# A two-layer graph kernel: setup with x in seven pieces, five splitter comparisons, the scale at the projection's bank, turned blocks in pairs, first counts amid the projection

**Profile.** One profiled execution on the slowest core, in us unless ns is written; L12 is line 12 of the kernel. 1 busy time (PEld: TensorE's weight loads), 2 busy tenths in 40 slices (PEclk: granted clock), 3 DMA queues, 4 the chain that ended last, 5 costly groups with the idle time before them and its releaser, 6 DMA issues.

```text
span 2156.6 us, 37155 instructions
## 1 busy us (share of the span) xinstructions
PE 2060.1 (96%) x14122; PEld 1737.5 (81%) x14122; DVE 1575.4 (73%) x3193; ACT 1592.4 (74%) x3865; POOL 104.2 (5%) x98
## 2 busy tenths in 40 slices
PE   5779999999999999999999999996999999999997
PEld 4657888888888888888888888885888888888886
DVE  7689999999999999999999999998222222222222
ACT  3568988988988888889889889886655555555553
POOL 5120010010001000010000000002000000000000
PEclk9969999999999999999999999998999999999998
DMA  6022121121112111121121111106534433343330
GB/s 179 14 78 93 66 80 75 61 85 76 61 75 85 61 76 75 61 85 73 64 77 69 68 66 77 68 16 226 194 143 141 139 139 139 139 139 139 139 139 18
DMA packets 64562, 204.96 MB, mean 95 GB/s; under 512 B 11389, under 2 KB 50635, under 8 KB 51835
## 3 DMA queue, kind: packets, MB, share of 16 engines
q1 hardware_dynamic: 59899, 195.88, 24.5%
q0 software_dynamic: 2800, 5.33, 0.9%
q10 hardware_dynamic: 1680, 1.31, 0.4%
HBM read 110.99 MB, written 91.51 MB: 94 GB/s over the span
## 4 chain that ended last, share of the span: by engine, by line
PE 84%; DVE 10%; DMA 3%; ACT 2%; issue 1%; POOL 0%; DVEq 0%; SPq 0%; POOLq 0%; ACTq 0%
PE ps_a L1950 12%; PE ps_k L1950 12%; PE ps_q L1858 11%; PE ps_m L1858 11%; PE ps_a L1858 11%; PE ps_k L1858 10%; PE ps_o L1906 4%; PE ps_t L1850 3%; PE ps_o L1850 3%; PE ps_h L1879 3%; DVE tl L1447 2%; DVE tl L1453 2%; DVE ohk L1435 1%; DVE ohl L1432 1%; ACT Cr L1664 1%
## 5 line engine op out<-in xcount | busy, mean ns | idle before, releaser
L1671 ACT ACTIVATE tl<-tl,q 128x384 f32<-128x384 f32 (+1 forms) x833 | 502.9, 604 | 56.8 <-DVE tl L1447 55.1
L1447 DVE SCALAR_TENSOR_TENSOR tl<-K,q,K 128x384 f32<-128x384 f32 (+1 forms) x833 | 497.8, 598 | 41.2 <-ACT K L1688 21.5
L1453 DVE SCALAR_TENSOR_TENSOR tl<-tl,Cr 128x384 f32<-128x384 f32 (+1 forms) x833 | 446.8, 537 | 0.4 <-ACT tl L1671 0.4
L1680 ACT ACTIVATE djunk<-Cr 128x384 bf16<-128x384 bf16 (+1 forms) x833 | 427.3, 513 | 0.1
L1858 PE MATMUL ps_q<-hv,tl 128*128 128x257 f32 x1274 | 390.1, 389 | 8.1 <-DVE tl L1453 8.0
L1858 PE MATMUL ps_m<-hv,tl 128*128 128x257 f32 x1176 | 358.5, 387 | 3.9 <-DVE tl L1453 3.9
L1858 PE MATMUL ps_k<-hv,tl 128*128 128x257 f32 x1176 | 358.7, 388 | 3.7 <-DVE tl L1453 3.7
L1858 PE MATMUL ps_a<-hv,tl 128*128 128x257 f32 x1176 | 356.1, 385 | 2.7 <-DVE tl L1453 2.7
L1950 PE MATMUL ps_a<-halves,tur 128*128 128x512 f32 x1176 | 287.0, 396 | 0.9 <-DVE usum L1495 0.9
L1950 PE MATMUL ps_k<-halves,tur 128*128 128x512 f32 x1127 | 275.5, 397 | 0.0
L1664 ACT ACTIVATE Cr<-ps_t 128x392 bf16<-128x392 f32 x392 | 194.6, 497 | 109.1 <-PE ps_t L1850 100.2
(11 more groups left out here) (184 smaller groups left out, 1964.1 us busy)
## 6 DMA issues: line engine op xcount, KB each, us to landing
countd<-Cr SPq DMA_DIRECT2D x49, 1568.0 KB, 5.8
ctb<-countd SPq DMA_DIRECT2D x49, 1568.0 KB, 6.6
x1d<-dx SPq DMA_DIRECT2D x49, 128.0 KB, 1.8
ux<-x1d SPq DMA_DIRECT2D x49, 128.0 KB, 6.4
dx<-in_x SPq DMA_DIRECT2D x48, 128.0 KB, 2.1
out<-uy SPq DMA_DIRECT2D x48, 128.0 KB, 6.6
f_in<-x1d SPq DMA_DIRECT2D x9, 640.0 KB, 8.6
xa<-in_x SPq DMA_DIRECT2D x2, 1536.0 KB, 18.6
```

Source lines behind the costliest of these rows:

```text
L1447: V.scalar_tensor_tensor(out=tl[:, t % NT, 0:n * W], in0=K1[c % 2][:, 0:n * W], scalar=q8[:, u:u + 1], in1=K2[c % 2][:, 0:n * W], op0=ALU. ...
L1453: V.scalar_tensor_tensor(out=tile3(c, u), in0=tile3(c, u), scalar=1e30, in1=Cr[:, s0:s0 + n, u, :], op0=ALU.min, op1=ALU.mult).then_inc(Z[ ...
L1671: A.activation(tl[:, t % NT, 0:n], tl[:, t % NT, 0:n], ACT.Exp, bias=q2[:, u:u + 1]) \
L1680: A.activation(djunk[:, 0:n, :], Cr[:, s0:s0 + n, u, :], ACT.Copy, accum_out=deg_p[:, u, c:c + 1]) \
```

**Old kernel.**

- time, median of 3 runs: 2154.66 us (2154.41 to 2155.11)
- the profiled execution, its span: 2158.51 us, 2156.6 us
- busy share: TensorE, VectorE, ScalarE, GpSimd: 96%, 73%, 74%, 5%
- first turned block on TensorE; last `hv` row on VectorE: 31.9 us; 101.4 us
- one projected tile to the next on TensorE, where nothing stalls (74 to 99 us): 1.09 us
- flag written; first one-hot tile; last count bank copied: 107.3; 111.7; 131.7 us
- first tile of the sums on TensorE: 139.5 us
- granted clock, 80 to 100, 100 to 120, 120 to 140, 140 to 160, 160 to 200 us: 1.00, 0.66, 0.59, 0.90, 1.00

**Reference program.**

```python
h = jnp.maximum(_layernorm(x), 0.0)
# layer 0: attention over edges
h = h @ Wv + bv;  q = h @ wq + bq;  k = h @ wk + bk
c = leaky_relu(q[src] + k[dst], 0.2)
ex = jnp.exp(c - segment_max(c, dst)[dst])
x = x + segment_sum(h[src] * (ex / segment_sum(ex, dst)[dst])[:, None], dst)
# layer 1
h = jnp.maximum(_layernorm(x), 0.0)
t1 = h @ W1
msg = (t1[src] + h[src] * h[dst] @ W2) / sqrt(out_deg[src] * out_deg[dst])[:, None]
x = x + l2_normalize(leaky_relu(where(in_cnt > 0, t1 + segment_sum(msg, dst), 0) + b, 0.01))
```

**Patch.**

- Splitters stand at every 320th destination, compared in five rounds in place of ten; of the 320 destinations gathered behind each only every 16th is compared, and a start is then up to 15 places early (the check takes 113 edges in place of 128). The starts are worked out in two batches (4 and 21) in place of five, the second when VectorE reaches tile 44.
- x comes in seven pieces. ScalarE takes ReLU of 2x less twice the mean (in place), and VectorE applies the scale where it reads the projection's bank. GpSimd makes the variances, between its gathers.
- TensorE turns two blocks into one bank, ScalarE copies both at once; three buffers.
- One-hots, counts and copies of the first two destination tiles move ahead of the flag, in among tiles 32 to 48 of the projection. `steps`, which `levels` reads, are made ahead of the branch.

The diff, cut to its core:

```diff
-SPL = 160
-NSP = 10
+SPL = 320
+SUB = 16
+NS = SPL // SUB
+NSP = 5
 PSP = E // SPL // NSP
 NJ = 25
 NG = NJ * W
 KJ = 4
 NKB = -(-NJ // KJ)
-JB = 5
-XP = (0, 13, 25, 37, 49)
-STD_AT = (0, 4, 16, 28)
+FJ = (0, 4, 25)
+XP = (0, 4, 8, 16, 24, 32, 40, 49)
+NX = len(XP) - 1
+NPAIR = -(-NK // 2)
+FOUND_AT = (0, 0, 0, 7, 0, 9, 9)
+STATS_TO = 10
+BELOW_AT = (0, 2)
+BASE_AT, FOUND_U, IOTA_U, KEYS_U, STARTS_U = 4, 13, 14, 28, 44
+OH_U = (32, 35, 37, 39, 40, 42, 45, 46)
+STD_AT = (0, 1, 2, 8, 12, 16, 19)
+KEYS_P = 15
+BUILD_P = 17
...
-            sp.wait_ge(S["idx_made"], JB)
+            sp.wait_ge(S["idx_made"], 2)
...
+            def variances(n):
+                us, G = slice(XP[n], XP[n + 1]), nc.gpsimd
+                pool.wait_ge(S["stats_made"], n + 1)
+                dif, sq = v_dif[:, us].unsqueeze(2), v_sq[:, us].unsqueeze(2)
+                G.tensor_tensor(dif, v_stats[:, us, 1:2], v_stats[:, us, 4:5], ALU.subtract)
+                own_p(G.tensor_tensor(sq, v_stats[:, us, 2:3], v_stats[:, us, 5:6], ALU.add))
+                G.tensor_tensor(dif, dif, dif, ALU.mult)
+                own_p(G.tensor_scalar(sq, sq, 4.0 / D, 4e-5, ALU.mult, ALU.add))
+                G.tensor_tensor(v_var[:, us].unsqueeze(2), sq, dif, ALU.add).then_inc(S["var_made"], 1)
+
...
+            for n in range(NX):
+                if n == 3:
+                    pool.wait_ge(S["base_made"], 1)
+                for j in range(sum(FOUND_AT[0:n]), sum(FOUND_AT[0:n + 1])):
+                    find(j)
+                variances(n)
+                if n == 3:
+                    windows(0)
...
+            def base_of():
+                dve.wait_ge(S["below_used"], NSP)
+                own(V.tensor_scalar(gs[:, 0, 0:NJ], mx[:, 0:NJ], -1.0, 0.0, ALU.add, ALU.max))
+                own(V.tensor_scalar(gs[:, 1, 0:NJ], gs[:, 0, 0:NJ], float(SPL), None, ALU.mult))
+                V.tensor_copy(gs_i[:, 0, :], gs[:, 1, 0:NJ]).then_inc(S["base_made"], 1)
+
+            def stats(u0, u1):
+                for u in range(u0, min(u1, NK)):
+                    if u in XP:
+                        dve.wait_ge(S[f"xd_in{XP.index(u)}"], 32 if u == XP[NX - 1] else 16)
+                    ins = V.bn_stats(v_stats[:, u, :], xa[:, u, :])
+                    if u + 1 in XP:
+                        n = XP.index(u + 1) - 1
+                        us = slice(XP[n], XP[n + 1])
+                        ins.then_inc(S["stats_made"], 1)
+                        dve.wait_ge(S["stats_made"], n + 1)
+                        V.scalar_tensor_tensor(out=v_nmr[:, us].unsqueeze(2), in0=v_stats[:, us, 1:2], scalar=-1.0,
+                                               in1=v_stats[:, us, 4:5], op0=ALU.mult, op1=ALU.subtract) \
+                            .then_inc(S["nrm_made"], 1)
+
+            def rstd_of(n):
                 us = slice(XP[n], XP[n + 1])
                 dve.wait_ge(S["std_made"], n + 1)
                 own(V.reciprocal(v_rstd[:, us], v_rstd[:, us]))
 
...
-                js = slice(b * JB, b * JB + JB)
-                dve.wait_ge(S[f"found_in{b}"], 16 * JB)
-                own(V.tensor_tensor(found_f[:, js, :], found[:, js, :], over_slots(thc[:, js], JB, SPL), ALU.is_lt))
+                j0, j1 = FJ[b], FJ[b + 1]
+                js = slice(j0, j1)
+                dve.wait_ge(S[f"found_in{b}"], 16 * (j1 - j0))
+                own(V.tensor_tensor(found_f[:, js, :], found[:, js, :].rearrange("p j (s t) -> p j s t", t=SUB)[:, :, :, 0],
+                                    over_slots(thc[:, js], j1 - j0, NS), ALU.is_lt))
                 own(V.tensor_reduce(gs[:, 2, js], found_f[:, js, :], AX.X, ALU.add))
-                own(V.tensor_tensor(gs[:, 4, js], gs[:, 2, js], gs[:, 1, js], ALU.add))
+                own(V.scalar_tensor_tensor(out=gs[:, 3, js], in0=gs[:, 2, js], scalar=float(SUB), in1=gs[:, 1, js],
+                                           op0=ALU.mult, op1=ALU.add))
+                own(V.tensor_scalar(gs[:, 4, js], gs[:, 3, js], 1.0 - SUB, 0.0, ALU.add, ALU.max))
                 own(V.tensor_scalar(gs[:, 5, js], gs[:, 4, js], float(E - W), None, ALU.min))
                 V.tensor_copy(gs_i[:, 1, js], gs[:, 5, js]).then_inc(S["idx_made"], 1)
 
-            def rows_out(u0, u1):
-                for u in range(u0, u1):
-                    dve.wait_ge(S["proj"], u + 1)
-                    V.tensor_tensor(hv[:, u, :], acc[u % 4][:, 0:D + 2], bias_a[:], ALU.add).then_inc(S["hv_made"], 1)
+            def row_out(u):
+                dve.wait_ge(S["proj"], u + 1)
+                V.scalar_tensor_tensor(out=hv[:, u, :], in0=acc[u % 4][:, 0:D + 2], scalar=v_rstd[:, u:u + 1],
+                                       in1=bias_a[:], op0=ALU.mult, op1=ALU.add).then_inc(S["hv_made"], 1)
 
...
+            below_of(1)
+            stats(XP[1], XP[2])
+            below_of(2)
+            stats(XP[2], STATS_TO)
             dve.wait_ge(S["bias_made"], 1)
-            rows_out(0, 4)
-            starts(0)
-            norms(1)
-            rows_out(4, 10)
-            stats(2)
-            starts(1)
-            rows_out(10, 16)
-            norms(2)
-            stats(3)
-            starts(2)
-            rows_out(16, 22)
-            starts(3)
-            rows_out(22, 28)
-            norms(3)
-            rows_out(28, 32)
-            starts(4)
-            own(V.tensor_copy(io_lo[:], slot[:].unsqueeze(2).to_broadcast([W, W, 2])))
-            own(V.tensor_copy(io_key[:], io_ki[:]))
-            rows_out(32, 36)
-            window_keys(0)
-            rows_out(36, NK)
+            done = STATS_TO
+            for u in range(NK):
+                upto = 15 + 9 * u // 8
+                stats(done, upto)
+                done = max(done, upto)
+                if u in XP:
+                    rstd_of(XP.index(u))
+                if u in BELOW_AT:
+                    below_of(3 + BELOW_AT.index(u))
+                if u == BASE_AT:
+                    base_of()
+                if u == FOUND_U:
+                    starts(0)
+                if u == IOTA_U:
+                    dve.wait_ge(S["pool_iota"], 10)
+                    own(V.tensor_copy(io_key[:], io_ki[:]))
+                if u == KEYS_U:
+                    window_keys(0)
+                if u == STARTS_U:
+                    starts(1)
+                for n, at in enumerate(OH_U):
+                    if at == u:
+                        one_hots(n // BB, n % BB)
+                row_out(u)
...
+            own(V.tensor_scalar(lim[:, 1:2], lim[:, 1:2], -1.0, None, ALU.mult))
+            own(V.tensor_scalar(lev[:], slot[:, 0:LV], lim[:, 3:4], lim[:, 1:2], ALU.mult, ALU.add))
+            V.tensor_tensor(steps[:], lev[:].unsqueeze(1).to_broadcast([W, NK, LV]),
+                            qk[:, :, 0:1].to_broadcast([W, NK, LV]), ALU.is_le).then_inc(S["steps_made"], 1)
...
+            def normals(u0, u1):
+                for u in range(u0, min(u1, NK)):
+                    if u in XP:
+                        act.wait_ge(S["nrm_made"], XP.index(u) + 1)
+                    A.activation(xa[:, u, :], xa[:, u, :], ACT.Relu, bias=v_nmr[:, u:u + 1], scale=2.0) \
+                        .then_inc(S["ha_made"], 1)
+
+            def copy_pair(p):
+                n = 2 * min(2, NK - 2 * p)
+                act.wait_ge(S["hnT"], p + 1)
+                if p >= 3:
+                    act.wait_ge(S["proj"], 2 * p - 4)
+                A.activation(vT[p % 3][:, 0:n, :], ps_tt[p % 2][:, 0:n, :], ACT.Copy).then_inc(S["vT_made"], 1)
...
+            normals(0, 4)
+            for p in range(NPAIR):
+                copy_pair(p)
+                if p == 0:
+                    std(0)
+                normals(max(4, 2 * p + 4), 2 * p + 6)
+                for n in range(1, NX):
+                    if STD_AT[n] == p:
+                        std(n)
+                if p == KEYS_P + 1:
+                    copy_keys(0)
+                if p > BUILD_P:
+                    for m in range(BANK_G):
+                        copy_first(BANK_G * (p - 1 - BUILD_P) + m)
+            for m in range(BANK_G * (NPAIR - 1 - BUILD_P), FIRST):
+                copy_first(m)
...
+            def build_first(n):
+                pe.wait_ge(S["oh0_full"], n + 1)
+                for a in range(BANK_G):
+                    m = BANK_G * n + a
+                    if m >= 2:
+                        pe.wait_ge(S["cb0_read"], m - 1)
+                    for g in range(BANK_G):
+                        gi = a * BANK_G + g
+                        last = TE.matmul(cb0[m % 2][:, g * KW:(g + 1) * KW], ohl[n % 2][:, gi // 2, :, gi % 2],
+                                         ohk[n % 2][:, gi // 2, :, gi % 2], start=True, stop=True)
+                    last.then_inc(S["cb0_full"], 1)
+
+            pe.wait_ge(S["pool_iota"], 4)
+            count_below(0)
+            count_below(1)
+            pe.wait_ge(S["ident_made"], 1)
+            turn(0)
+            turn(1)
+            pe.wait_ge(S["bias_made"], 1)
```

(191 more changed lines are left out.)

76 lines of the change are left out of this document (24 added, 52 removed).

**Effect.** Change in run time: -0.55%.

| | before | after |
|---|---|---|
| time, median (range) | 2154.89 us (2154.41 to 2156.14) | 2144.26 us (2143.01 to 2144.85) |
| ratio, 95% interval | | 0.9945 (0.9933 to 0.9956) |
| the profiled execution, its span | 2158.51 us, 2156.6 us | 2143.01 us, 2141.1 us |
| first turned block on TensorE; last `hv` row | 31.9; 101.4 us | 14.7; 97.5 us |
| last starts ready; `levels` starts | 85.6; 131.7 us | 90.7; 114.5 us |

The time lies above the forecast range (2122 to 2142 us). The traced executions differ by 15.5 us in the span, the timed ones by 10.6; the experiments come back to that.

The account below looks back on a forecast made before the run. The prediction took the start of `levels` to set the gain: starts ready near 85 us plus about 24 us put it near 109.5 instead of 131.66, 22 us earlier, giving 2132 us, range 2122 to 2142.

Parts of the forecast that it names:

- the first counts (some 20 us) leave the chain: Ahead of `levels`: 20 us of one-hots, banks and copies leave the chain, being done amid the projection.
- the starts are ready at about 85 us as before: At tile 44 of the projection: VectorE reaches it near 83 us, and the last starts are ready near 85.
- their way to `levels` stays at 24 us: Last starts to `levels`: 18.5 us to `ab`, 3.3 to the flag, some 2.4 for limits and steps.
- only the setup counts and the later work follows it one for one: From `levels` on: both kernels do the same work, so the gain is how much earlier `levels` starts, 22 us.
- GpSimd keeps up: During the projection: 25 gathers at 985 ns and 0.3 of issue, and 8 of windows, end near 74 us.
- the clock falls as before: Ahead of `levels`: TensorE idles some 12 us, so the clock falls as it did before the change.
- its way to slower: Projection: variances behind gathers and banks waiting for ScalarE stall it by 26 us, for 2159 us; slower 0.03.

**Why the prediction was right in direction and the gain half of what was forecast.**

The forecast was 22 us less: the first counts (some 20 us) leave the chain ahead of `levels`, the starts are ready at about 85 us as before, and their way to `levels` stays at 24 us. Eight traces, by the chain of waits (us; "first key row" is the time at which ScalarE copies it, 5.0 to 6.3 us behind the start of `levels`; the last column is the span less that time):

| kernel | starts ready | `levels` starts | first key row | span | behind it |
|---|---|---|---|---|---|
| before | 85.6 | 131.7 | 136.6 | 2156.6 | 2020.0 |
| before, again | 82.8 | 131.0 | 136.0 | 2156.8 | 2020.8 |
| the change | 90.7 | 114.5 | 120.7 | 2141.1 | 2020.4 |
| the change, again | 92.6 | 118.1 | 124.3 | 2144.1 | 2019.8 |
| the change, variances first | 84.4 | 110.2 | 116.4 | 2135.3 | 2018.9 |
| the change, starts at tile 40 | 87.2 | 112.3 | 117.6 | 2138.8 | 2021.2 |
| the change, no way through memory | none | 105.7 | 111.9 | 2132.4 | 2020.5 |
| the change, counts behind the flag | 82.7 | 132.6 | 137.9 | 2158.3 | 2020.4 |

- **That only the setup counts and the later work follows it one for one: right.** Behind the first key row every span is 2018.9 to 2021.2 us.
- **That moving the counts is the gain: right.** The main cause of the 10.6 us (13.3 on another chip) is that one-hots, counts and bank copies of the first two destination tiles left the chain. With them alone put back behind the flag, and all else of the change kept, the kernel took 2162.1 us beside a kernel before at 2159.0, ratio 1.0011 (1.0001 to 1.0020). By themselves the earlier projection, the five comparisons and the pairs bring nothing. Whether the counts could have been moved without them no run shows: amid the projection the counts take time of their own, as the starts were ready at 82.7 us without them and at 90.7 and 92.6 us with them.
- **That the starts' way to `levels` stays at 24 us: right.** It took 23.8 and 25.5 us in the two traces. With the transfers through memory left out, `levels` started at 105.7 us and the time was 2135.2 us.
- **That GpSimd keeps up and the starts are ready near 85 us: wrong, and this is the step that failed.** They were ready at 90.7 and 92.6 us. The forecast had the end of the gathers about right (74 us; the last ended at 73.7), but counted GpSimd as busy time only. It gave VectorE 22 us from tile 32 to tile 44 of the projection (61 to 83 us); VectorE took 30.4 (58.0 to 88.4 us). The variances stand in its order behind the gathers, and ScalarE, also in order, stands still for them (5.8 and 4.1 us) with bank copies behind; TensorE waits twice for 4.0 us and VectorE 5.5 us for tile 38. Behind each of these waits the granted clock was lower (0.50 from 62.6 to 66.4 us, 0.57 from 76.3 to 79.6 us), and a projected tile took 2.1 us in place of 1.1. This is the stall that the prediction named as its way to slower, at some 6 us in place of 26. With the variances moved ahead of the gathers the starts were ready at 84.4 us and the time was 2137.3 us, where the changed kernel took 2145.8 on another chip; before took 2158.6 on the one and 2159.0 on the other. With that the forecast gain is nearly there (21.3 of 22). That the starts then come so near the forecast 85 us is partly luck: VectorE was at tile 44 by 78.3 us, not 83, and then waited 3.7 us for gathers that ended at 79.6 us, not 74.
- **That the clock falls as before: wrong by about a microsecond.** The counts kept TensorE at work up to `levels` before; now it works 1.5 of the 16 us from 98 to 114. One line of each trace over the key rows' four small products (us, then busy time of TensorE, its loads, VectorE, ScalarE, GpSimd, the granted clock, DMA share, GB/s), before and after:

```profile
135.40:136.70 1.30, 1.16 (x8) 0.97 (x8) 0.07 (x2) 0.43 (x2) 0.00 (x0) 1.00 1.09 463
```

```profile
118.60:120.80 2.20, 2.07 (x8) 1.78 (x8) 0.04 (x1) 0.45 (x2) 1.67 (x2) 0.50 0.98 381
```

The granted clock is 1.00 (2.4 GHz) before and 0.50 (1.2 GHz) after. From the start of `levels` to the first key row it takes 6.24 us in place of 4.99: 17.16 us gained at `levels` are 15.91 at the key row. That the idle stretch brings the lower clock is argued and not shown. With the starts worked out at tile 40, and with the way through memory left out, TensorE had little to do for the last 6 us ahead of `levels`, and the key rows' products ran at 1.00 in the one and at 0.50 in the other.

- **The rest of the miss lies between traces and timed runs.** The forecast read its 22 us in an execution of before that took 2158.5 us and took them off timed runs at 2154.7. The traces give 15.5 us (first of each) and 12.7 us (second of each), the timed runs 10.6 and 13.3. So of the 11.4 us between 22 and 10.6 some 4.8 were lost by `levels`, 1.3 by the key row, 0.4 behind it, and 4.9 are the difference between the traced and the timed executions. The setup itself varies between executions and chips: the one transfer of the starts took 15.2 to 18.6 us in seven traces, and the kernel before took 2154.9 us on one chip and 2158.6 and 2159.0 on two others. Why before was faster on the first is open; no trace shows an execution of it near 2155 us.

**What to carry to other kernels.**

When work is put between the steps of an in-order engine, ask what stands ahead of it in that engine's order and who feeds that: a one-microsecond chain of small operations on GpSimd, queued behind nine gathers that nobody needs yet, held three engines up. Put what others wait for ahead of what only the far end needs. And follow a stage's gain to the one wait that ends it: here the projection began 17 us earlier and the last starts came no sooner, and these with their way through memory set the end in both kernels.

**What the runs showed of the hardware.**

- A gather issued by GpSimd takes 0.95 us there, but 1.64 and 1.82 us where it began while VectorE made a pair of one-hots: the gather begun at 62.46 us ended at 64.28, when the pair of one-hots begun at 62.23 us ended (64.35). One begun late in a pair, at 71.54 us, took 0.96 us. With the variances moved ahead, four of the last eleven took 1.60 to 1.78 us. With the one-hots put behind the flag, none of the same nine gathers took over 1.03 us. The Trainium skill's page "SBUF — State Buffer", section "SBUF: two separate sides", says that GpSimd and VectorE share a pair of ports, and that a VectorE operation with two inputs in SBUF and a GpSimd operation that reads SBUF exclude each other there, the one that starts first holding the pair for its whole length. A one-hot has two inputs in SBUF and a gather reads its places (`gs_i`) there; the trace agrees for these gathers, by that 0.95 against 1.82 us. It does not agree the other way round: the pair of one-hots begun at 70.46 us, 0.18 us behind a gather, took its usual 1.22 and 0.97 us, and there the measurement decides.
- The transfer of the starts to memory moves 13 KB and takes 15.2 to 18.6 us. Between 84 and 102 us of before that queue carries 3,344 packets for it. The Trainium skill's page "DMA: Bandwidth & Descriptors", section "Rules for kernel authors", says that a transfer whose last dimension is not contiguous becomes one descriptor per element; the 3,344 packets, 16 more than its 3,328 elements of four bytes, agree.
